# Giving the first layer's fill an instruction order of its own on TensorE, VectorE and ScalarE

### What does this kernel compute?

```python
x = x + attn_a(layernorm(x), Wq, bq, Wk, bk, Wv, bv)   # x: (16, 256, 128), 16 heads of 8, blocks of 64 positions
x = x + ffn(layernorm(x), Wr, Wg, Wu, Wd)              # 8 experts of 128 x 512, the best 2 per token
x = x + attn_b(layernorm(x), w_tor, b_tor, in_proj_w, in_proj_b, out_w, out_b)
x = x + ffn(layernorm(x), Wr, Wg, Wu, Wd)
```

### What was edited?

The passes s = -3 to 0 of the loops of TensorE, VectorE and ScalarE are written out as straight lists, and the loops start at s = 1. Each list holds the same operations as before, in another order. On ScalarE `normalise1(1)` now stands ahead of `out_k(0)`, `weight_high(0)` and `(1)` between `out_k(0)` and `out_q(0)`, and `normalise1(2)` and `out_xT(1)` ahead of `out_v(0)` and `rise_up(0, 0)`. On TensorE `turn_x(1)` stands ahead of `project_q(0)`, and `score(0, 0)` behind `fold_weights`. No operation, buffer or semaphore is added.

```diff
--- before.py
+++ after.py
@@ -597,7 +597,56 @@
                     last = nc.tensor.transpose(psO[:, x * P:(x + 1) * P], side[:, x * P:(x + 1) * P], k.ident)
                 last.then_inc(flipped, 1)
 
-            for s in range(-3, QUADS + 1):
+            turn_x(0)
+            project_k(0)
+            turn_x(1)
+            project_q(0)
+            fold_weights()
+            score(0, 0)
+            fold_bias()
+            project_v(0)
+            score(0, 1)
+            project_k(1)
+            score(1, 0)
+            turn(0, 0, 0)
+            score(1, 1)
+            project_q(1)
+            turn(0, 0, 1)
+            turn(0, 1, 0)
+            score(2, 0)
+            turn(0, 1, 1)
+            turn(1, 0, 0)
+            project_v(1)
+            turn(1, 0, 1)
+            turn(1, 1, 0)
+            score(2, 1)
+            turn_x(2)
+            mixing(0)
+            project_k(2)
+            score(3, 0)
+            turn(1, 1, 1)
+            score(3, 1)
+            flip(0)
+            turn(2, 0, 0)
+            turn(2, 0, 1)
+            project_q(2)
+            turn(2, 1, 0)
+            mixing(1)
+            turn(2, 1, 1)
+            score(4, 0)
+            turn(3, 0, 0)
+            flip(1)
+            turn(3, 0, 1)
+            project_v(2)
+            mixing(2)
+            turn(3, 1, 0)
+            score(4, 1)
+            turn(3, 1, 1)
+            turn_x(3)
+            score(5, 0)
+            turn(4, 0, 0)
+
+            for s in range(1, QUADS + 1):
                 if 0 <= s + 2 < QUADS:
                     project_k(s + 2)
                 if 0 <= s < QUADS:
@@ -610,8 +659,6 @@
                     mixing(2 * s + 1)
                 if 0 <= s + 2 < QUADS:
                     project_q(s + 2)
-                if s == -2:
-                    fold_weights()
                 if 0 <= s - 1 < QUADS:
                     turn_x2(s - 1)
                 if 0 <= s + 1 < QUADS:
@@ -622,8 +669,6 @@
                     route_logits(s - 1)
                 if 0 <= s + 2 < QUADS:
                     score(2 * (s + 2), 0)
-                if s == -2:
-                    fold_bias()
                 if 0 <= s + 1 < QUADS:
                     turn(2 * (s + 1) + 1, 0, 0)
                 if 0 <= s + 2 < QUADS:
@@ -839,7 +884,22 @@
             nc.vector.tensor_copy(k.wv[1][:, :].rearrange("p (g i e) -> p g i e", g=4, e=HD),
                                   psF[:, 2 * D:3 * D].rearrange("p (i g e) -> p g i e", g=4, e=HD)).then_inc(unfolded, 1)
 
-            for s in range(-3, QUADS + 3):
+            measure1(2)
+            peak(0, 0)
+            shift(0, 0)
+            take_row()
+            peak(0, 1)
+            shift(0, 1)
+            peak(1, 0)
+            shift(1, 0)
+            split_row()
+            peak(1, 1)
+            shift(1, 1)
+            peak(2, 0)
+            shift(2, 0)
+            measure1(3)
+
+            for s in range(1, QUADS + 3):
                 if 0 <= s - 2 < QUADS:
                     measure2(s - 2)
                 if 0 <= s < QUADS:
@@ -852,8 +912,7 @@
                     weigh(s - 3)
                     find_places(s - 3)
                 if 0 <= s + 3 < QUADS:
-                    if s >= -1:
-                        measure1(s + 3)
+                    measure1(s + 3)
                 if 0 <= s - 1 < QUADS:
                     divide(2 * (s - 1))
                 if 0 <= s < QUADS:
@@ -862,8 +921,6 @@
                     count(s - 3)
                 if 0 <= s < QUADS:
                     shift(2 * s + 1, 0)
-                if s == 0:
-                    split_row()
                 if 0 <= s < QUADS:
                     peak(2 * s + 1, 1)
                     shift(2 * s + 1, 1)
@@ -878,8 +935,6 @@
                     scale_gap(s - 2)
                 if 0 <= s + 1 < QUADS:
                     shift(2 * (s + 1), 0)
-                if s == -1:
-                    take_row()
 
             make_table(k, dve, r, psX)
 
@@ -967,7 +1022,54 @@
                 act.wait_ge(staged[s % 4], 16 * (s // 4 + 1))
                 nc.scalar.activation(k.wgu[:, s // 2, s % 2, 0, :], stage[s % 4][:, :], ACT.Copy).then_inc(weights_high, 1)
 
-            for s in range(-3, QUADS + 2):
+            normalise1(0)
+            out_xT(0)
+            normalise1(1)
+            out_k(0)
+            weight_high(0)
+            weight_high(1)
+            out_q(0)
+            normalise1(2)
+            out_xT(1)
+            out_v(0)
+            rise_up(0, 0)
+            out_k(1)
+            out_flat(0, 0, 0)
+            rise_up(0, 1)
+            out_q(1)
+            out_flat(0, 0, 1)
+            out_flat(0, 1, 0)
+            rise_up(1, 0)
+            rise_up(1, 1)
+            out_flat(0, 1, 1)
+            out_flat(1, 0, 0)
+            rise_up(2, 0)
+            out_flat(1, 0, 1)
+            out_flat(1, 1, 0)
+            out_v(1)
+            out_xT(2)
+            weight_high(2)
+            weight_high(3)
+            out_side(0)
+            out_k(2)
+            out_flat(1, 1, 1)
+            rise_up(2, 1)
+            out_flat(2, 0, 0)
+            out_flat(2, 0, 1)
+            weight_high(4)
+            weight_high(5)
+            out_q(2)
+            rise_up(3, 0)
+            out_flat(2, 1, 0)
+            out_side(1)
+            out_flat(2, 1, 1)
+            normalise1(3)
+            rise_up(3, 1)
+            out_flat(3, 0, 0)
+            out_v(2)
+            out_flat(3, 0, 1)
+
+            for s in range(1, QUADS + 2):
                 if 0 <= s < QUADS:
                     out_flat(2 * s + 1, 1, 0)
                     out_side(2 * s)
```

### Where does the old version spend its time?

One profiled execution on the slowest core, in us unless ns is written; L12 is line 12 of the kernel. 1 busy time (PEld: TensorE's weight loads), 2 busy tenths in 40 slices (PEclk: granted clock), 3 DMA queues, 4 the chain that ended last, 5 costly groups with the idle time before them and its releaser, 6 DMA issues. The chain is left out here.

```text
span 840.7 us, 27093 instructions
## 1 busy us (share of the span) xinstructions
PE 713.3 (85%) x8836; PEld 578.7 (69%) x8837; DVE 505.9 (60%) x1795; ACT 520.7 (62%) x1016; POOL 365.1 (43%) x446
## 2 busy tenths in 40 slices
PE   8889989723999999999787899975099999999970
PEld 4556667612888888888545687864078888888860
DVE  5888879651555555565374667754355555555545
ACT  4999989402666666666258888741066666666630
POOL 3357876873233333333441026677613333333330
PEclk9999999856999999999989999996599999999995
DMA  8144111121111111111261001111211111111118
GB/s 216 39 115 129 46 48 60 50 86 43 44 50 45 48 48 47 49 45 48 95 201 28 4 11 38 43 42 50 73 40 50 46 48 48 45 51 45 48 32 300
DMA packets 56923, 54.46 MB, mean 65 GB/s; under 512 B 8496, under 2 KB 47408, under 8 KB 56848
## 3 DMA queue, kind: packets, MB, share of 16 engines
q1 hardware_dynamic: 43504, 30.91, 13.5%
q0 software_dynamic: 8640, 18.11, 6.6%
q10 hardware_dynamic: 4704, 4.39, 1.6%
HBM read 29.51 MB, written 23.86 MB: 63 GB/s over the span
## 5 line engine op out<-in xcount | busy, mean ns | idle before, releaser
L1747 POOL DMA_INDIRECT expert_out<-moe_a_out,moe_a_place x71 | 68.0, 958 | 145.4 <-DVE moe_a_out L1903 145.4
L1747 POOL DMA_INDIRECT expert_out<-moe_b_out,moe_b_place x71 | 68.0, 958 | 144.7 <-DVE moe_b_out L1903 144.7
L1779 PE MATMUL wide<-wgu,moe_a_hi 128*128 x284 | 94.7, 414 | 0.1
L1779 PE MATMUL wide<-wgu,moe_b_hi 128*128 x284 | 94.7, 414 | 0.0
L1152 POOL DMA_INDIRECT routed<-stream,lb_place x64 | 62.4, 975 | 39.7 <-issue 15.9
L1795 PE MATMUL wide<-wd,moe_a_hidT 128*128 x568 | 75.4, 276 | 1.5 <-DVE moe_a_out L1903 0.7
L1795 PE MATMUL wide<-wd,moe_b_hidT 128*128 x568 | 75.3, 276 | 1.3 <-DVE moe_b_out L1903 0.7
L403 POOL DMA_INDIRECT routed<-stream,la_place x64 | 62.9, 983 | 23.0 <-issue 17.2
L1795 PEld LDWEIGHTS wide<-wd,moe_a_hidT 128*128 128x128 f32 x568 | 69.0, 192 | 2.3 <-issue 2.3
L1795 PEld LDWEIGHTS wide<-wd,moe_b_hidT 128*128 128x128 f32 x568 | 69.0, 192 | 2.0 <-issue 2.0
L1854 ACT ACTIVATE moe_a_glow<-wide 128x512 f32<-128x512 f32 x71 | 42.6, 599 | 43.9 <-PE wide L1779 43.9
(11 more groups left out here) (285 smaller groups left out, 1750.1 us busy)
## 6 DMA issues: line engine op xcount, KB each, us to landing
moe_a_rows<-routed SPq DMA_DIRECT2D x71, 67.0 KB
moe_b_rows<-routed SPq DMA_DIRECT2D x71, 67.0 KB
lb_outs<-expert_out SPq DMA_DIRECT2D x8, 512.0 KB, 4.2
stream<-in_x SPq DMA_DIRECT2D x8, 256.0 KB, 6.6
la_stage<-in_wg SPq DMA_DIRECT2D x8, 256.0 KB, 2.7
la_stage<-in_wu SPq DMA_DIRECT2D x8, 256.0 KB, 4.4
wd<-in_wd SPq DMA_DIRECT2D x8, 256.0 KB, 4.8
kept<-stream SPq DMA_DIRECT2D x8, 256.0 KB, 2.6
```

The costliest lines, as they stand in the source:

```text
L1747: pool.indirect_dma_start(d.expert[:, :], bass.IndirectOffsetOnAxis(ap=place[s % 4][:, 0:1], axis=0), out[u][:, :], None).then_inc(stored[ ...
L1779: last = nc.tensor.matmul(ps[u][:, :], x[u][:, :], w(j, part), start=i == 0, stop=i == 2)
```

### How long did it take before?

| what | value |
| --- | --- |
| time of the kernel before, median of 3 runs | 847.97 us (840.87 to 852.07) |
| time of the profiled execution | 842.86 us |
| its span in the trace | 840.7 us |
| TensorE, VectorE, ScalarE, GpSimd busy over the span | 85%, 60%, 62%, 43% |
| ScalarE busy in 10 to 15, 15 to 20, 20 to 25, 25 to 30 us | 2.13, 3.83, 3.68, 5.00 us of 5 |
| ScalarE busy in 40 to 50, 50 to 60 us | 10.00, 9.96 us of 10 |
| ScalarE busy in 60 to 80, 80 to 100, 100 to 120 us | 19.58, 18.39, 16.64 us of 20 |
| the granted TensorE clock in 10 to 15, 15 to 20, 25 to 30, 30 to 35 us | 0.66, 1.00, 0.81, 0.85 |

### Faster or slower?

New time over old: 1.0063, so slower.

| what | before | after |
| --- | --- | --- |
| median of 38 runs each | 846.20 us (840.45 to 853.42) | 851.26 us (846.79 to 856.76) |
| ratio, with its 95% interval | 1 | 1.0063 (1.0048 to 1.0079) |
| time of the profiled execution | 842.86 us | 850.43 us |
| its span | 840.7 us | 848.4 us |
| ScalarE starts `out_side(2)`, the second short copy behind the end of the fill | 54.62 us | 62.09 us |

The change makes the kernel slower by 0.63%, 5.1 us between the medians. The spans of the two profiled executions differ by 7.7 us, more than the medians do, and the traces show where: 7.5 us at the end of the fill, 7.6 at the routing table, 7.7 at the end. Nearly all of it arises in the first 60 us and is carried through every later stage.

What follows compares the result with a forecast made beforehand. The prediction took ScalarE to set the pace in the fill; 2.46 + 0.2 us of its idle time filled, less 1.2 + 0.5 us new, gave about 1.0 us gained: 847.0 us, range 841 to 852.

Steps and rivals of the forecast that it cites:

- What ScalarE idles is the account: Up to the end of the fill: the change can win only ScalarE's earlier idle time, 2.46 us behind K of quad 0.
- ScalarE sets the pace from 25 us on: In the fill: ScalarE is busy without a gap from 25 us, its work the same in both orders.
- Quad 1 normalised from about 13.3 us: On ScalarE: 1.65 us of normalising starts at about 13.3 us and uses only 0.2 us of the first gap.
- the copies of K 1.5 us later: On ScalarE: the copies of K of quad 0 start 1.5 us later, behind the normalising of quad 1.
- the first scores 2.7 us later: In quad 0: two weight copies (1.18 us) also stand ahead of q, so the first scores come about 2.7 us later.
- The values of quad 2 ready at 20.79 us, and so a gap of about 1.2 us behind q: On ScalarE behind q: it waits about 1.2 us for values that VectorE and GpSimd have ready only at 20.79 us.
- About 0.5 us of waiting for VectorE behind that: On ScalarE: normalising and copies fill the time of VectorE's first softmax pair, leaving only about 0.5 us of waiting.
- about 1.0 us gained in all: Over the fill: 2.46 + 0.2 us of idle time filled, 1.2 + 0.5 us new, so about 1.0 us gained.
- The rival that was named: In the fill: later first scores make VectorE the engine waited for; 2.7 us carried to the end, about 850.5 us.

### Why was the prediction wrong?

**What the measured outcome comes from.** The changed kernel took 851.26 us against 846.20, a ratio of 1.0063 (1.0048 to 1.0079). The forecast was 1.0 us gained; 5.1 us were lost. The cause lies in the early part of the new order, up to the copies of K of quad 1 and the second exponential, in the first 35 us. With this early part alone, the rest in the old order, the kernel took 1.0052 (1.0021 to 1.0082) of the time before; with the late part alone 1.0006 (0.9979 to 1.0033). The early part holds up the engines through each other's lists. TensorE turns quad 1 ahead of q and of the fold (small products of weights that VectorE reads), and waits 2.54 us for the normalised quad. The fold ends at 19.87 us and no longer at 16.27, VectorE waits for the fold before it measures quad 2, GpSimd's root of quad 2 is ready at 24.39 and not at 20.79, and ScalarE idles for 5.21 us ahead of normalising quad 2, with V and the first exponential behind it in its list. TensorE then idles for 3.96 us and works at half clock up to 39.9 us. K of quad 1 is copied 4.7 us late and the fill ends 7.5 us late; these are still 7.6 us at the routing table and 7.7 at the end of the trace. How the loss divides between the waits and the half clock is open.

**What ScalarE idles is the account: right; that ScalarE sets the pace from 25 us on: not in the changed kernel.** Its busy time in 20 to 40 us fell from 18.48 to 11.42 us, and those 7.1 us are nearly the whole difference of the two traces. But from 27.86 us TensorE worked for 16 us without a wait, up to 39.9 us mostly at half clock, and ScalarE waited for it.

**Quad 1 normalised from about 13.3 us, the copies of K 1.5 us later, the first scores 2.7 us later: right in size.** They were at 13.29 us, 1.4 us later, and 2.9 us later (19.80 us against 16.89). The reason was only half right: at 19.80 us TensorE had just finished the fold, while q was out at 19.22. The two weight copies ahead of q therefore cost the scores nothing in this trace. Where the fold was early, the late q did cost: with the turn of quad 1 put back behind the fold, TensorE waited 3.62 us for it.

**The values of quad 2 ready at 20.79 us, and so a gap of about 1.2 us behind q: wrong, and this is the step that failed.** The prediction took a time from the old trace for an operation whose own list was untouched, and didn't follow what fed it. The time hung on VectorE's wait for the fold (4.66 us long before the change), and the fold stood in TensorE's list behind the moved turn. The gap was 5.21 us and not 1.2, since the values came at 24.39 us. With the turn put back behind the fold, or with quad 2 measured ahead of the wait for the fold, this gap is zero; each gave a ratio of 1.0043 (1.0007 to 1.0079 and 1.0001 to 1.0086). So this wait is real, but it is only a part: behind it came a gap of 2.67 or 2.91 us ahead of V, for matmuls that ran at half clock (1.98 us and not 1.15).

**About 0.5 us of waiting for VectorE behind that, and about 1.0 us gained in all: wrong.** The prediction didn't ask what TensorE and VectorE would stand behind. K of quad 1 must wait for the copy of V, since both use one PSUM bank, and the new order put the next scores of quad 0, which needed neither, behind this K: TensorE idled for 3.96 us and VectorE for 4.55. With quad 2 normalised behind the first exponential both long gaps were gone, and the profiled execution ended its fill 0.3 us late; the ratio was still 1.0046 (1.0014 to 1.0078), the quotient of the medians 1.0026.

**The clock was left out of the sum.** Behind TensorE's gap of 2.54 us, q of quad 0 and the fold took 3.97 us and not 3.05; the granted clock was 0.60 in 15 to 20 us, and 1.00 before the change. Behind its gap of 3.96 us the granted clock was 0.50 to 0.58 from 25 to 40 us, and K of quad 1 took 2.05 us, not 1.02. That idleness between bursts brings the clock to half, which then also slows the work behind the gap, is what the Trainium skill describes (TensorE: Matmul & The Clock Gate, "HAM oscillation — how this bites in real kernels"); this trace agrees. What this costs in all isn't shown. With 17 matmuls of ones put on TensorE in the gap of 3.96 us, the granted clock was 1.00 from 25 to 40 us, and K of quad 1 and the seven operations behind it took 6.93 us and not 12.06; but the added matmuls held K back by up to 2.2 us, the fill still ended 4.0 us late, and the kernel took 1.0068 (1.0034 to 1.0102) of the time before.

**The rival that was named, slower at about 850.5 us because VectorE would have five softmax halves in a row: near in time, wrong in mechanism.** VectorE was not the engine that the fill waited for because of its work. It did less in 20 to 40 us (13.85 us against 16.73) and stood waiting for scores.

**The time of 851.26 us lies inside the range of 841 to 852: luck.** The range was as wide as the spread of single runs, and the sum behind it had the wrong sign.

**What stays open.** The three single moves that each take away a part of the hold-up gave 1.0043, 1.0043 and 1.0046, with intervals of 0.3 to 0.4% on each side that overlap each other and the change itself. They don't tell how the 5.1 us divide between the wait through the fold, the late q, the scores behind K of quad 1 and the half clock. Where the gap through the fold was taken away but the granted clock was 0.50 in 25 to 35 us, the fill ended 4.8 and 4.2 us late; in the one trace with the full clock in all of 20 to 40 us it ended 0.3 us late. So the half clock may be a large share, but no run varies it alone. Nor was it tried to put the normalising of quad 1 and the weight copies back behind q alone, or those scores back ahead of K.

### What carries over to other kernels?

When an operation moves ahead in an engine's list, what it waits for now delays everything that stood ahead of it before; follow that delay through the lists of all other engines, the untouched ones too, before a time of the old trace is used. Moving work into a gap pays only if its inputs are there at the gap's start: here quad 1's came at 13.24 us, when the gap was nearly over. In a fill, look first at the operations that release another engine (here q and the fold): preparing a later tile ahead of them cost more than it gained here. A small side computation such as the fold can hold up three engines if a list waits for it in its middle. And count what a new wait does to the clock of the matmuls behind it.

### What was not expected of the hardware?

The granted clock early in the launch differs between executions of the same list. The kernel with the added matmuls in TensorE's gap has, up to 23.9 us, exactly the changed kernel's instructions, and yet the granted clock in 15 to 20 us was 1.00 in its trace and 0.60 in the changed kernel's, and q of quad 0 took 1.02 us and 1.91 us; the fold ended at 17.6 us and not 19.87, and ScalarE's gap was 3.28 us and not 5.21. So one trace can show a gap of the fill too large or too small by some 2 us, which may be why two profiled executions differ by 7.7 us where the medians differ by 5.1. The Trainium skill says that the number of slow matmuls at a kernel's start differs from run to run (TensorE: Matmul & The Clock Gate, "What's actually happening"). In these two traces the start itself was alike, with a granted clock of 1.00 in the first 10 us; they differ behind an early wait, of 2.25 us and of 2.54 us.

The lateness at the end of the fill isn't always what reaches the routing table. From the one to the other it took 132.7 us before and 132.9 after, but 133.6 us in the trace with the turn put back behind the fold, 134.3 with quad 2 normalised behind the exponential, 134.4 with the early part alone, 135.3 with the added matmuls and 135.9 with quad 2 measured ahead of the fold. The last two had stretches of a granted clock of 0.83 there (in 60 to 80 us and 120 to 140 us). Why was not looked into.
